# A linear recurrence's denominators: their inverse by ScalarE's logarithm and exponential and one Newton step, in place of VectorE's reciprocal

### What does this kernel compute?

```python
def step(carry, kv_t):
    p, q, o = carry
    kt, vt = kv_t
    no = jnp.maximum(o, u + kt)
    A = jnp.exp(o - no)
    E = jnp.exp(u + kt - no)
    y = (A * p + E * vt) / (A * q + E)
    no2 = jnp.maximum(w + o, kt)
    A2 = jnp.exp(w + o - no2)
    E2 = jnp.exp(kt - no2)
    return ((A2 * p + E2 * vt, A2 * q + E2, no2), y)
...
x = x + jnp.tanh(g_xattn[0]) * wkv(w, u, _layernorm(x), ctx_2048)
x = x + jnp.tanh(g_ffn[0]) * ffn0(_layernorm(x))      # 2 of 8 experts and a shared one
x = x + jnp.tanh(g_xattn[1]) * attention(_layernorm(x), ctx_2048, ctx_2048)
x = x + jnp.tanh(g_ffn[1]) * ffn1(_layernorm(x))      # 6 of 64 experts and a shared one
```

### What was edited?

The denominator's inverse is no longer one VectorE operation in two halves. ScalarE takes the logarithm of the denominators and the exponential of its negative, into sum_q, which is free by then. VectorE multiplies denominator and seed, and then forms (product - 2) x seed, the negative of one Newton step's result; the quotient multiplies by it and by -1. The cap on the bonus factor falls from exp(50) to exp(44).

```diff
-BONUS_MAX = float(np.exp(50.0))
+BONUS_MAX = float(np.exp(44.0))
...
+        log_s, seed_s = m.sem("log_of_den"), m.sem("seed_of_inverse")
...
+                def seed(b):
+
+                    act.wait_ge(den_s, b.i + 1)
+                    nc.scalar.activation(sum_q[:, :, 1:], den[:, :, 1:], ACT.Ln).then_inc(log_s, 1)
+                    act.wait_ge(log_s, b.i + 1)
+                    nc.scalar.activation(sum_q[:, :, 1:], sum_q[:, :, 1:], ACT.Exp, scale=-1.0).then_inc(seed_s, 1)
+
...
                     if not b.last:
                         pre(b.after())
+                    seed(b)
                     if not b.first:
                         gaps(b.before())
                         tanh_gate(b.before(), 1)
...
-                def inverse(b, some):
-                    dve.wait_ge(den_s, b.i + 1)
-                    v.reciprocal(den[:, some, LATER], den[:, some, LATER]).then_inc(inverse_s, 1)
+                def seed_error(b):
+
+                    dve.wait_ge(seed_s, b.i + 1)
+                    v.tensor_tensor(den[:, :, LATER], den[:, :, LATER], sum_q[:, :, LATER], ALU.mult).then_inc(inverse_s, 1)
+
+                def negative_inverse(b):
+
+                    dve.wait_ge(inverse_s, 2 * b.i + 1)
+                    v.scalar_tensor_tensor(den[:, :, LATER], den[:, :, LATER], 2.0, sum_q[:, :, LATER],
+                                           ALU.subtract, ALU.mult).then_inc(inverse_s, 1)
...
-                    v.tensor_tensor(yT[:, :, LATER], num[:, :, LATER], den[:, :, LATER], ALU.mult).then_inc(y_done, 1)
+                    v.scalar_tensor_tensor(yT[:, :, LATER], num[:, :, LATER], -1.0, den[:, :, LATER],
+                                           ALU.mult, ALU.mult).then_inc(y_done, 1)
...
-                    inverse(b, slice(0, KC // 2))
+                    seed_error(b)
                     if one:
                         hidden(one, 1)
-                    inverse(b, slice(KC // 2, KC))
+                    negative_inverse(b)
                     quotient(b)
```

### What did one profiled run look like?

The page is one execution under the profiler, slowest core; times in us unless marked ns, Lnnn a source line. Parts: engine busy times, 40 slices in busy tenths (PEclk is TensorE's granted clock), DMA queues, the critical chain, the costliest instruction groups (busy, mean ns, idle before and its releaser), DMA issues.

```text
span 2101.0 us, 35475 instructions
## 1 busy us (share of the span) xinstructions
PE 1922.3 (91%) x12003; PEld 1369.5 (65%) x12003; DVE 1304.4 (62%) x3018; ACT 749.7 (36%) x2182; POOL 841.3 (40%) x836
## 2 busy tenths in 40 slices
PE   2999999989999998699999999999999869888886
PEld 2766767657777776477777777777877744333332
DVE  6999999967444443677777777777777612222221
ACT  3333333315222221555555555555555211111110
POOL 5666666636433333413434334433333322111211
PEclk9999999999999999689999999999999989999998
DMA  7533333242333332412222222222222279999995
GB/s 256 166 101 100 99 101 99 87 132 87 103 105 105 101 103 81 178 61 78 85 86 87 87 76 72 71 71 72 71 71 106 106 307 404 403 401 407 406 402 152
DMA packets 110947, 319.67 MB, mean 152 GB/s; under 512 B 29810, under 2 KB 38002, under 8 KB 102452
## 3 DMA queue, kind: packets, MB, share of 16 engines
q1 hardware_dynamic: 83908, 264.96, 33.6%
q0 software_dynamic: 26720, 52.41, 8.6%
q10 hardware_dynamic: 144, 0.03, 0.0%
HBM read 257.20 MB, written 62.06 MB: 152 GB/s over the span
## 4 chain that ended last, share of the span: by engine, by line
PE 39%; DMA 17%; DVE 14%; issue 4%; ACT 2%; POOL 1%; SPq 0%; POOLq 0%; DVEq 0%; ACTq 0%
DMA out<-routed_ym,routed_place 16%; PE attn_ffn_ps L352 10%; PE routed_gu_ps L352 10%; PE attn_score_ps L1472 3%; PE attn_tr_ps L1485 3%; PE routed_y_ps L1116 3%; DVE attn_nmax L1799 3%; PE routed_y_ps L352 2%; PE routed_xt_ps L1084 1%; PE attn_route_ps L1517 1%; ACT attn_pr L1645 1%; PE attn_out_ps L1499 1%; PE attn_score_ps L1475 1%; DVE attn_chosen L1854 1%; DVE second_ffn_room L1804 1%
## 5 line engine op out<-in xcount | busy, mean ns | idle before, releaser
L1645 ACT ACTIVATE attn_pr<-attn_score_ps,attn_nmax 128x128 f32<-128x128 f32 x496 | 201.4, 418 | 194.1 <-DVE attn_nmax L1799 194.1
L1758 POOL DMA_INDIRECT list<-attn_pair,attn_pos x192 | 190.9, 994 | 65.7 <-issue 62.0
L352 PE MATMUL attn_ffn_ps<-attn_xnT_high,second_ffn_wgu_high 128*128 128x256 f32 x704 | 207.9, 295 | 7.1 <-DVE attn_hT_low L1891 4.2
L352 PE MATMUL attn_ffn_ps<-attn_xnT_low,second_ffn_wgu_high 128*128 128x256 f32 x704 | 197.3, 280 | 0.0
L352 PE MATMUL attn_ffn_ps<-attn_xnT_high,second_ffn_wgu_low 128*128 128x256 f32 x704 | 197.2, 280 | 0.0
L324 POOL TENSOR_SCALAR attn_norm_var_eps<-attn_norm_mean_var 128x2 f32<-128x2 f32 x31 | 7.2, 231 | 416.0 <-DVE attn_norm_mean_var L318 416.0
L2067 POOL DMA_INDIRECT out<-routed_ym,routed_place x32 | 50.2, 1570 | 293.1 <-DMA out<-routed_ym,routed_place 263.2
L1799 DVE TENSOR_REDUCE attn_nmax<-attn_score_ps 128x2 f32<-128x256 f32 x248 | 126.0, 549 | 54.8 <-PE attn_score_ps L1475 54.0
L352 PEld LDWEIGHTS attn_ffn_ps<-attn_xnT_high,second_ffn_wgu_high 128*128 128x128 f32 x704 | 132.9, 189 | 20.6 <-DVE attn_hT_low L1891 13.0
L1056 POOL DMA_INDIRECT y<-routed_ys,first_ffn_pair x71 | 72.3, 1018 | 181.2 <-DVE routed_ys L1212 171.3
L352 PEld LDWEIGHTS attn_ffn_ps<-attn_xnT_low,second_ffn_wgu_high 128*128 128x128 f32 x704 | 133.2, 189 | 0.0
(11 more groups left out here) (296 smaller groups left out, 4857.3 us busy)
## 6 DMA issues: line engine op xcount, KB each, us to landing
second_ffn_room<-in_w_gu SPq DMA_DIRECT2D x16, 2816.0 KB, 31.6
second_ffn_more<-in_w_gu SPq DMA_DIRECT2D x16, 2816.0 KB, 31.6
second_ffn_room<-in_w_down SPq DMA_DIRECT2D x16, 1536.0 KB, 23.7
second_ffn_more<-in_w_down SPq DMA_DIRECT2D x16, 1536.0 KB, 25.3
wkv_x<-in_x SPq DMA_DIRECT2D x32, 512.0 KB, 4.3
second_ffn_room<-y SPq DMA_DIRECT2D x30, 512.0 KB, 5.5
wkv_vT<-in_ctxT SPq DMA_DIRECT2D x16, 512.0 KB, 4.9
xn<-wkv_xn SPq DMA_DIRECT2D x16, 512.0 KB, 2.8
```

Source lines behind the costliest of these rows:

```text
L352: ins = nc.tensor.matmul(out, a[i], b[j], start=start and n == 0, stop=stop and n == 2)
L1645: nc.scalar.activation(pr[u % 2][:, a, j:2 * j + 1, :].rearrange("p k t -> p (k t)"), score_ps[:, a, KEYS[j]], ACT.Exp, bias=nmax[u % 2][: ...
L1758: nc.gpsimd.indirect_dma_start(io["list1"], bass.IndirectOffsetOnAxis(ap=pos[b.s][:, j, k:k + 1], axis=0), pair[b.s][:, j, k, :], None, bo ...
```

### How fast was the old version?

| | before |
|---|---|
| time, median of 3 runs | 2104.33 us (2102.61 to 2106.93) |
| profiled execution, own time | 2102.67 us |
| its span | 2101.0 us |
| TensorE matmul busy | 1922.3 us (91%) |
| VectorE busy | 1304.4 us (62%) |
| ScalarE busy | 749.7 us (36%) |
| GpSimd busy | 841.3 us (40%) |
| reciprocals of this stage | 32, of 3.33 us |
| first and last quotient start | 32.7 and 430.6 us |

### What was expected?

VectorE, busy 25.72 us of each 26.4 us turn, sets the pace, TensorE (25.42) just behind. About 1.0 us a turn over 15 turns gives 15 us, the first turn 1: 2104.3 - 16 = 2088 us, range 2080 to 2103.

### Faster or slower?

The edit cost 1.1% of the run time.

| | before | changed |
|---|---|---|
| time, median (lowest to highest) | 2105.21 us (2102.61 to 2106.93) | 2127.95 us (2126.81 to 2129.97) |
| ratio, 95% interval | | 1.011 (1.0093 to 1.0128) |
| span of the profiled execution | 2101.0 us | 2125.1 us |
| VectorE busy | 1304.4 us | 1279.9 us |
| ScalarE busy | 749.7 us | 821.1 us |

The kernel became 1.1% slower. VectorE did 24.5 us less and ScalarE 71.4 us more. The next stage starts 23.8 us later and the span is 24.1 us longer, so the loss lies in the recurrence's stage and is neither given back nor enlarged later.

What follows compares the result with a forecast made beforehand.

Steps and rivals of the forecast that it cites:

- VectorE and TensorE are nearly tied, so only 1.05 us a turn can be won: Each turn's end: VectorE saves 4.0 us, but TensorE's last gate matmuls let the residual start only 1.05 us earlier.
- Two new passes at 1.3 us each: VectorE, each turn: two passes over 1,020 columns, priced from the quotient's 1.31 us, 2.6 us against 6.66 of reciprocals.
- Two table loads, ahead of the logarithm and ahead of the next tanh: ScalarE, each turn: two loads at 1.28 us and two passes at 1.06 us, hidden unit near 270.5, as before.
- The first turn gives something back: First turn, with no such matmuls beside it: may give the whole 4.0 us, of which 1 was counted.
- Later stages only move: Stages after the recurrence: they should only move earlier, 2104.3 - 16 = 2088 us.
- The rival with three loads and draining: ScalarE: three loads a turn, 0.7 us draining each, turn 1.9 us longer, 2133 us; slower in all had 0.13.
- The rival of three loads without draining: ScalarE: three loads a turn, no draining, still leave a gain of 0.4 us a turn, 2098 us; no chance of its own.

Runs made afterwards that it cites:

- ScalarE's part alone: The kernel before, reciprocals and quotient untouched, plus the change's two table loads and two passes on ScalarE, result unused: 2109.61 us, ratio 1.0021.

### Why was the prediction wrong?

The forecast was 2088 us, with VectorE saving 4.0 us a turn of which 1.0 us would reach the end. The kernel took 2127.95 us, 1.1% more than before, with a turn of 27.6 us against 26.4.

**What sets the time.** Two delays in a row on VectorE, ahead of the hidden unit that TensorE needs next. VectorE first waits 2.4 us for a seed that lies behind two table loads, and then its multiply, which reads two tensors of SBUF, is held by a GpSimd pass: it ends 1.08 us behind that pass (260.73 and 259.65) and takes 2.6 us in place of 1.2. The second new pass is held in the same way (2.8 us). From the residual that opens the turn at 239.40 us, ScalarE is free for the seed after 13.94 us (253.34), the seed is there 4.73 us later (258.07), and VectorE then works 8.94 us without a gap until the next residual (267.01): 27.61 us. TensorE's wait of 1.78 us for hidden unit 1 runs beside this and is not what the turn ends with, as the last tanh is done 0.5 us before VectorE takes it up. With passes of 1.3 us that read one tensor, loads in place, the turn was 25.77 us and the kernel took 2104.3 us. With the loads gone and the two-tensor passes kept it was 26.2 us on average and 2108.1 us. With neither it was 25.1 us and 2094.9 us. So on the floor of 25.1 us the loads alone cost 0.67 us a turn, the holding alone 1.07 and both together 2.52: together they cost more than their sum. Part of the 1.07 is one of the nine turns, in which the multiply took 5.70 us; the other eight took 25.92 us, 0.82 over the floor. In the changed kernel the multiply meets GpSimd's second pass and without the loads mostly the first; that this, and the missing slack behind a late seed, makes the excess is argued and not shown. Neither delay alone makes the turn longer than before.

**Step by step.**

- *VectorE and TensorE are nearly tied, so only 1.05 us a turn can be won.* Right, and slightly too careful: without holding and loads the turn was 25.1 us, 1.26 us under the 26.36 before.
- *Two new passes at 1.3 us each.* Wrong, and this is the step that turned the sign. The 1.31 us came from the quotient, which in the turn that was read starts when GpSimd's pass is nearly over. That row holds the warning, read with GpSimd's: GpSimd's pass ended at 271.62 + 2.37 = 273.99, the quotient at 275.07, again 1.08 us later. In the first turn of the kernel before the same quotient takes 2.59 us, and ends at 35.30, 1.07 us after GpSimd's pass. The two pairs, of the turn that was read and of the first:

```profile
271.62 2.37 POOL L720 TENSOR_TENSOR first_ffn_down<-first_ffn_down,wkv_vT 128x1024 f32<-128x1024 f32 x1 [1.17 <-ACT first_ffn_down L634]
...
273.76 1.31 DVE L805 TENSOR_TENSOR wkv_yT<-first_ffn_down 128x1020 f32<-128x1020 f32 x1
...
31.89 2.34 POOL L713 TENSOR_TENSOR first_ffn_down<-first_ffn_down,wkv_drift 128x1024 f32<-128x1024 f32 x1 [2.21 <-ACT first_ffn_down L628]
32.71 2.59 DVE L805 TENSOR_TENSOR wkv_yT<-first_ffn_down 128x1020 f32<-128x1020 f32 x1
```

  The reciprocals read one tensor and took 3.33 us each while GpSimd ran beside them. The change replaced work that GpSimd can't hold with work that it can, in the very stretch where GpSimd makes its three passes of 2.35 us. With the loads kept and one-tensor passes of 1.30 us in their place, so nearly the length that was forecast, the turn was 25.77 us, 1.85 under the changed kernel's and under the 26.36 before. In the changed kernel itself the multiply took 1.22 us in the first turn, where no GpSimd pass met it, and 2.6 us in a later one, where one did. The Trainium skill, in "SBUF — State Buffer", section "SBUF: two separate sides", says that a VectorE operation with two SBUF inputs and a GpSimd operation that reads SBUF take one shared pair of ports by an exclusive lock, for the whole instruction. These traces agree with it: two-tensor passes of 1.22 us ended 1.08 us behind GpSimd's pass, one-tensor passes beside the same GpSimd pass kept their 1.30 us, and in the kernel without loads a GpSimd pass of 2.35 us took 3.33 behind VectorE's.
- *Two table loads, ahead of the logarithm and ahead of the next tanh.* The number and the 1.28 us were right, the place of the second was not: it stands ahead of the exponential, and the tanh behind it needs none. The seed came 4.7 us after ScalarE was free (253.34 to 258.07), not 3.6, and the tanh was done after 5.1 us, not 5.5. What it cost once nothing was held is 0.67 us a turn (25.77 against 25.10); the forecast had about 0. The Trainium skill, in "ScalarE: Activation LUTs", section "Table sets: the hidden batching unit", counts one load for a logarithm followed by an exponential, since one set has both; here there is a load before each of the two in all 16 turns, and the measurement decides.
- *The first turn gives something back.* Wrong in sign: it lost 5.4 us. The seed waits on ScalarE until the next sequence's keys have been copied at 31.9 us, and is there at 36.63, where the reciprocals used to begin at 26.15. About 2.0 of the 5.4 are the second pass, held for 3.25 us in place of 1.22. Without the loads the turn lost 2.8 us.
- *Later stages only move.* Right: 23.8 us at the end of this stage, 24.1 at the end of the span.
- *The rival with three loads and draining*, 2133 us, came near the measured time for a reason that does not hold: there are two loads, and the instruction after each starts 0.01 us behind it. The rival of three loads without draining, at 2098 us, was also mis-summed: one more load of 1.28 us puts the tanh at 270.9 and the hidden unit at 271.7 instead of 270.5, 1.2 us late and so more than the 1.05 us that could be won.

**The sum of the changed kernel**, from the residuals: 5.4 us in the first turn, 7.6 in the next five, 11.3 in the nine after them (1.25 each), 0.5 given back in the last: 23.8 us. The five early turns hold one of 29.1 us, in which TensorE's clock fell, as told below.

What stays open: the early turns. Around 100 us VectorE waits for the load of x for 3.31 us with one-tensor passes, 4.18 with neither delay and 2.26 with ScalarE's part alone, 0.56 before, and not at all in the changed kernel and the one without loads. The first experts' weights are issued from the same queue shortly before. It takes back part of a gain; no run was made on it.

### What carries over to other kernels?

Price a new VectorE pass not by the shortest row of its size but by what GpSimd does in the slot where it will stand: a pass over two SBUF tensors ended 1.1 us behind GpSimd's, one-tensor reciprocals of 184 and 510 columns were left alone. When work moves to ScalarE, follow what it now hangs behind (in the first turn the key copies, which put the seed at 36.63 us) and see where each table load falls, not only how many there are. And two delays that are each harmless can make a loss in series: here taking either one away brought the kernel back to the time before within 0.2%, though by edits that give up the right result and so only price the delay.

### What did the runs show of the hardware?

- The holding works both ways, and who goes next is not fixed. In the kernel without loads VectorE's multiply usually got its turn between two GpSimd passes and held the second (3.33 us in place of 2.35); in three of sixteen turns GpSimd's second pass went first, and the multiply took 5.7 us. In those three the multiply had started 0.02 to 0.05 us behind GpSimd's first pass, in twelve others 0.6 us or more behind it; why the order differs is not shown.
- VectorE's hidden units, which read one tensor of SBUF and one of PSUM, were not held: 0.42 us while GpSimd's pass from 260.82 to 263.19 ran beside it.
- TensorE's clock dropped once in this stage of the changed kernel. In the turn after 155.12 TensorE had waited 2.04 us for hidden unit 1, and the clock granted over the next stretch was 0.56, where the same matmuls otherwise run at 1.00. Between the levels of 2.4 and 1.2 GHz that is mostly the lower one. Matmuls that take 1.99 us took 3.46:

```profile
177.55 3.46 PE L564 MATMUL wkv_ffn_ps<-wkv_xnT,wkv_wg 128*128 128x256 f32 x8 [2.04 <-DVE wkv_hT L898]
...
177.50:181.10 3.60, 3.55 (x9) 2.90 (x10) 3.56 (x2) 1.18 (x5) 1.66 (x1) 0.56 0.36 98
261.50:265.30 3.80, 3.72 (x16) 2.96 (x16) 3.77 (x3) 1.21 (x5) 1.69 (x1) 1.00 0.37 106
```

  That turn was 29.1 us long, 1.5 us over its neighbours, and such matmuls at the lower level account for that much (3.46 - 1.99 = 1.47). In the kernel with neither delay TensorE waited 3.04 us at 104.23, behind a late load of x, and the clock granted from 104.2 to 110 was 0.50. Waits of 1.78 us in the changed kernel's other turns and of 2.29 us in one were not followed by a drop, nor was one of 2.36 us in the kernel without loads, so the length of one wait does not tell where the clock falls.
